# Shorter unread matmuls in 19 elimination steps, the first four updates of X finished in PSUM, and an earlier memset

**Profile.** The page is one execution under the profiler, slowest core; times in us unless marked ns, Lnnn a source line. Parts: engine busy times, 40 slices in busy tenths (PEclk is TensorE's granted clock), DMA queues, the critical chain, the costliest instruction groups (busy, mean ns, idle before and its releaser), DMA issues.

```text
span 470.6 us, 11337 instructions
## 1 busy us (share of the span) xinstructions
PE 429.0 (91%) x4617; PEld 274.5 (58%) x4617; DVE 287.5 (61%) x808; ACT 221.8 (47%) x459; POOL 89.2 (19%) x108
## 2 busy tenths in 40 slices
PE   8999999999959999899968888877689999999987
PEld 4666655565636666666645665566434665656554
DVE  3698844576674644667737666567878555644422
ACT  3245533242037979687777677523256241421200
POOL 5059999950000000000000000013500000000000
PEclk9999999999979999899959899999969999999999
DMA  6996000000000000000000000000000000000011
GB/s 171 316 296 187 3 4 1 2 2 2 0 0 1 1 2 2 3 1 3 1 5 3 5 4 3 3 0 1 2 1 1 13 23 16 26 13 27 15 37 39
DMA packets 7785, 14.55 MB, mean 31 GB/s; under 512 B 2541, under 2 KB 6098, under 8 KB 7607
## 3 DMA queue, kind: packets, MB, share of 16 engines
q1 hardware_dynamic: 7732, 13.82, 9.8%
HBM read 11.37 MB, written 2.38 MB: 29 GB/s over the span
## 4 chain that ended last, share of the span: by engine, by line
PE 73%; DVE 12%; ACT 9%; issue 5%; ACTq 0%; DVEq 0%
PE psum L886 12%; PE psum L470 12%; PE psum L904 12%; PE psum L737 6%; PE psum L570 3%; DVE MX L1273 2%; PE psum L812 2%; PE psum L723 2%; ACT scratch L998 2%; PE psum L662 2%; PE psum L642 2%; ACT big L1030 2%; PE psum L582 2%; PE psum L687 2%; PE psum L526 1%
## 5 line engine op out<-in xcount | busy, mean ns | idle before, releaser
L886 PE MATMUL psum<-scratch,W 128*128 128x512 f16 (+1 forms) x252 | 60.9, 393 | 2.3 <-DVE scratch L1268 2.3
L470 PE MATMUL psum<-ident 128*128 128x320 f32 (+2 forms) x156 | 59.9, 472 | 0.0
L737 PE MATMUL psum<-WQ,scratch 128*128 128x288 f16 (+1 forms) x336 | 51.3, 297 | 5.0 <-DVE scratch L1279 5.0
L904 PE MATMUL psum<-W,big 128*128 128x288 f16 x432 | 55.7, 286 | 0.0
L464 POOL TENSOR_TENSOR X<-X,big 128x288 f32<-128x288 f32 x16 | 12.6, 794 | 225.4 <-DVE big L1388 224.2
L1108 ACT ACTIVATE big<-psum 128x512 f32<-128x512 f32 x36 | 21.5, 599 | 68.5 <-PE psum L886 68.4
L904 PEld LDWEIGHTS psum<-W,big 128*128 128x128 f16 x432 | 41.0, 98 | 13.7 <-issue 3.8
L1273 DVE TENSOR_REDUCE MX<-psum 128x8 f32<-128x1024 f32 x32 | 39.0, 1219 | 15.7 <-PE psum L687 15.2
L998 ACT ACTIVATE scratch<-psum,MOD 128x512 f32<-128x512 f32 (+3 forms) x48 | 34.2, 773 | 20.3 <-PE psum L662 7.3
L886 PEld LDWEIGHTS psum<-scratch,W 128*128 128x128 f16 (+1 forms) x252 | 25.3, 101 | 30.1 <-issue 3.7
L1412 DVE TENSOR_SCALAR big<-big 128x512 f16<-128x512 f32 x36 | 15.3, 424 | 44.1 <-ACT big L1108 44.0
(11 more groups left out here) (209 smaller groups left out, 767.3 us busy)
## 6 DMA issues: line engine op xcount, KB each, us to landing
X<-in_x_dram SPq DMA_DIRECT2D x4, 576.0 KB, 15.7
out_dram<-big SPq DMA_DIRECT2D x16, 144.0 KB, 1.7
big<-in_L_cond_W_dram SPq DMA_DIRECT2D x1, 2268.0 KB
big<-in_L_cond_ada_w_dram SPq DMA_DIRECT2D x2, 864.0 KB, 18.6
stage<-in_L_cond_fc_w_dram SPq DMA_DIRECT2D x1, 1296.0 KB
big<-in_L_cond_fc_w_dram SPq DMA_DIRECT2D x1, 1152.0 KB
stage<-in_L_cond_qkv_w_dram SPq DMA_DIRECT2D x1, 864.0 KB
big<-in_L_cond_fc_w_dram SPq DMA_DIRECT2D x3, 144.0 KB
```

The source lines that it names most:

```text
L470: pe.matmul(out[:, 0:cols], left, left[:, 0:1].broadcast_to([P, cols]), start=True, stop=True)
L737: mm = pe.matmul(UB[gu % 2][:, 0:D], HT[0:r, n % 2, a_, P * a:P * a + P], WQ[0:r, w_, D * w:D * w + D], start=(p_ == 0), stop=(p_ == 6))
L886: mm = pe.matmul(FB[idx % 3], W1[0:r, w_, P * m:P * m + P], HT[0:r, n % 2, a_, :], start=(p_ == 0), stop=(p_ == 6))
L904: mm = pe.matmul(YB[t % 2][:, 0:D], g[:, a_, f, cols], W2[:, w_, f, :], start=False, stop=(f == NF - 1 and w_ == 1))
```

**Timings so far.**

- median of three runs: 472.64 us
- profiled execution, its own time: 472.34 us
- span of its profile: 470.6 us
- busy share: TensorE, VectorE, ScalarE, GpSimd: 91%, 61%, 47%, 19%
- TensorE clock granted, 20 to 130 us: 1.00 of full speed
- the same, 134 to 136 us, 136 to 140 us, 140 to 142 us, 142 to 144 us: 0.61, 0.50, 0.69, 1.00
- TensorE busy in 132 to 134, 134 to 136, 136 to 138 us: 0.64, 0.00, 0.41 of 2 us

**Task.**

```python
def _L0_cond_ref(x, cond, P, W, b):            # x (2, 1024, 288), P (288, 64)
    U, _ = jnp.linalg.qr(P)
    R = _rotation(cond, W, b)                  # expm of a skew matrix (64, 64) made from silu(cond) @ W.T + b
    z = jnp.einsum('btn,nd->btd', x, U)
    z_rot = jnp.einsum('btd,bde->bte', z, R)
    return x + jnp.einsum('btd,nd->btn', z_rot - z, U)

def _L1_cond_ref(x, c, ...):                   # a transformer block, 16 heads, MLP of 4 * 288
    ada = jax.nn.silu(c) @ ada_w + ada_b
    shift_msa, scale_msa, gate_msa, shift_mlp, scale_mlp, gate_mlp = jnp.split(ada, 6, axis=1)
    x = x + gate_msa[:, None, :] * _attention(_modulate(_layernorm(x), shift_msa, scale_msa), ...)
    return x + gate_mlp[:, None, :] * _mlp(_modulate(_layernorm(x), shift_mlp, scale_mlp), ...)
```

**Change tried.** In the steps 4 to 6 and in those that carry a piece of `ada` or of ZT (34 to 49), the unread matmul has 192 columns instead of 320. In all steps the exponential's matmuls come ahead of it. Two unread matmuls after the elimination give way to identity matmuls that put X into PSUM; the delta of the first four tiles adds to it there, ScalarE copies the sum to X, and VectorE takes only its statistics. Three unread matmuls follow the fourth delta, and the six ahead of `turn(0)` are gone. `turn` waits for each tile of a normalised chunk rather than for the whole. `ones_rows` moves on VectorE from behind the tiles 6 and 7 to ahead of the first `split`.

```diff
--- before.py
+++ after.py
@@ -215,6 +215,7 @@
         MISC = bank[7]
         TWOP, BELOW, IIP, ROTP = MISC[R:P, 0:R], MISC[:, 2 * R:3 * R + 2], bank[2][:, 0:2 * R], bank[5]
         UPPER, LOWER = slice(0, R), slice(R, P)
+        XB = [bank[2], bank[3], bank[7], bank[4]]
         BRP = SPREAD[1][0:WROWS, D:D + WTILES]
 
 
@@ -231,15 +232,17 @@
             pieces += [(n, p_) for p_ in range({"P'": 6, "mod": 3}.get(w, 4 if w[0] == "a" else 6 if w[1] == 3 else 4))]
         last_piece = {n: i for i, (n, _) in enumerate(pieces)}
         ROWS_AT = 4
-        PRELUDE, KEEP = 2, 320
+        PRELUDE, KEEP, SHORT = 2, 320, 192
         LAG = 2
         EXP_AT = 44
-        piece_at, k, room = [], 7, 2
+        piece_at, k, room, full = [], 7, 2, set(range(ROWS_AT, ROWS_AT + 3))
         for n, _ in pieces:
             alone = work[n] == "ada 0" or work[n] in ((0, 3), (1, 3))
             if alone and room == 1:
                 k += 1
             piece_at.append(k)
+            if alone:
+                full.add(k)
             room -= 1
             if alone or not room:
                 k, room = k + 1, 2
@@ -581,10 +584,10 @@
                     pe.wait_ge(a_sign, j + 1)
                     pe.matmul(out, SG[LOWER, j:j + 1].broadcast_to([R, R]), GA[LOWER, k:R + k + 1],
                               start=False, stop=True).then_inc(a_row, 1)
-                if k < R:
-                    clock(EXPM if k < EXP_AT else SPREAD[1], ident[:, :], KEEP)
                 if 0 <= k - EXP_AT - 2 < NEXP:
                     exp_step(k - EXP_AT - 2)
+                if k < R:
+                    clock(EXPM if k < EXP_AT else SPREAD[1], ident[:, :], SHORT if k in full else KEEP)
                 for i, (n, p_) in enumerate(pieces):
                     if piece_at[i] == k:
                         filler(n, p_)
@@ -605,6 +608,14 @@
                     skew_matrix()
 
 
+            def kept(t):
+
+                if t == 1:
+                    pe.wait_ge(fill_done, FG)
+                if t == 3:
+                    pe.wait_ge(fill_done, FG + 1)
+                pe.matmul(XB[t][:, 0:D], ident[:, :], X[:, t, :], start=True, stop=False)
+
             for p_ in range(3):
                 filler(FG, p_)
             pe.wait_ge(basis, 2)
@@ -620,34 +631,31 @@
                 g = slice(R * b, R * b + R)
                 mm = pe.matmul(ROTP[g, 0:R], T1[g, :], V2[g, :], start=True, stop=True)
             mm.then_inc(rot_psum, 1)
-            clock(SPREAD[0], ident[:, :], 3 * R)
+            kept(0)
             pe.wait_ge(rot_sb, 2)
             for b in range(B):
                 g = slice(R * b, R * b + R)
                 mm = pe.matmul(PIV[0][g, 0:D], NTs[g, :], PT2[g, :], start=True, stop=True)
             mm.then_inc(rot_psum, 1)
-            clock(SPREAD[0], ident[:, :], KEEP)
+            kept(1)
             pe.wait_ge(rot_sb, 3)
-            pe.wait_ge(fill_done, FG)
 
             def delta(t):
 
-                if t == FG % 2:
-                    pe.wait_ge(fill_done, FG + 1)
-
-                if t >= 2:
-                    pe.wait_ge(x_rot, t - 1)
+                if t == TPC:
+                    pe.wait_ge(bn_s, 2 * TPC)
+                if t >= TPC:
+                    pe.wait_ge(x_rot, max(t - 1, TPC))
                 b, a = divmod(t, 8)
                 g = slice(R * b, R * b + R)
-                pe.matmul(FILL[t % 2][:, 0:D], ZT[g, P * a:P * a + P], ROT[g, :], start=True, stop=True).then_inc(delta_ready, 1)
+                out = XB[t] if t < TPC else FILL[t % 2]
+                pe.matmul(out[:, 0:D], ZT[g, P * a:P * a + P], ROT[g, :], start=t >= TPC, stop=True).then_inc(delta_ready, 1)
 
             def turn(n, blocks=(0, 1, 2)):
 
                 attended = NCH <= n < 2 * NCH
                 if attended:
                     pe.wait_ge(o_norm, 8 * ((n - NCH) // 2 + 1))
-                else:
-                    pe.wait_ge(xn_ready, modulated(n) + 1)
                 for b in blocks:
                     r0, k = BLK[b]
                     idx = 3 * n + b
@@ -658,6 +666,10 @@
                     for j in range(TPC):
                         cols = slice(P * j, P * j + P)
                         rows = 96 if b == 2 else P
+                        if b == 0 and not attended:
+                            pe.wait_ge(xn_main, TPC * modulated(n) + j + 1)
+                        if b == 2 and not attended:
+                            pe.wait_ge(xn_ready, modulated(n) + 1)
                         if n < NCH:
                             mm = pe.matmul(f[0:rows, cols], XN[:, n % 2, j, r0:r0 + rows], order[:, :], start=True, stop=True)
                             continue
@@ -738,11 +750,15 @@
                                    start=(p_ == 0), stop=(p_ == 6))
                 mm.then_inc(qk_ready, 1)
 
-            for t in range(TPC + 2):
+            for t in range(TPC):
+                if t >= 2:
+                    kept(t)
                 delta(t)
-                clock(SPREAD[0], ident[:, :], 2 * P)
-            for _ in range(6):
-                clock(SPREAD[0], ident[:, :], 2 * P)
+            for _ in range(3):
+                clock(PIV[1], ident[:, :], 2 * P)
+            for t in range(TPC, TPC + 2):
+                delta(t)
+                clock(PIV[1], ident[:, :], 2 * P)
             turn(0)
             for t in range(TPC + 2, 2 * TPC):
                 delta(t)
@@ -1029,6 +1045,9 @@
                 else:
                     act.copy(columns(QKT[pr // 4][:, w, :], 16 * (pr % 4), q), src.rearrange("p (h v m) -> p h v m", h=4, v=16)).then_inc(col_done, 1)
 
+            for t in range(TPC):
+                act.wait_ge(delta_ready, t + 1)
+                act.copy(X[:, t, :], XB[t][:, 0:D]).then_inc(x_rot, 1)
             norm_root(0)
             turn_out(0, 0)
             norm_root(1)
@@ -1292,16 +1311,17 @@
                     stat(0, t)
 
             for t in range(TPC):
-                rotated(t)
+                dve.wait_ge(x_rot, t + 1)
+                stat(0, t)
             norm_scales(0)
             dve.wait_ge(fill_done, FG)
             source(0, 0)
             for t in range(TPC, TPC + 2):
                 rotated(t)
+            ones_rows(0)
             split(0)
             for t in range(TPC + 2, 2 * TPC):
                 rotated(t)
-            ones_rows(0)
             norm_scales(1)
             source(1, 0)
             def low(gu):
```

**Predicted.** TensorE's own stream was taken to set the period of elimination steps with ZT. 4.0 - 0.3 + 4.7 = 8.4 us, less some 1 us for the clock, left 7.4 us: 465.2 us, range 462.8 to 468.3 us.

**Outcome.** The kernel now needs 2.3% less time.

The kernel after takes 462.0 us (462.08 and 461.96) where the kernel before takes 472.6: the ratio is 0.977, with a 95% interval of 0.975 to 0.979. That is 10.6 us less by the times and 10.2 by the spans of the two profiles, 470.6 and 460.4 us. The profiled execution of the kernel after took 462.08 us. Executions more than 1.5% above the fastest of their kernel (481.7 and 488.1 us here, and up to 499.5 us in the experiments) are left out of every comparison of times.

The account below looks back on a forecast made before the run.

Parts of the forecast that it names:

- 0.21 us from each of 19 steps, 4.0 us: Elimination: unread matmuls of 192 columns take 0.53 us, not 0.74 us at 320, saving 4.0 us over 19 steps.
- Putting the exponential ahead costs 0.3 us: Elimination: the reordering shortens nothing and may expose weight loads in steps with no other work; 0.3 us charged.
- starts about 2 us earlier: Behind the elimination: fewer unread matmuls, additions in PSUM and tile-wise waits start `turn(0)` about 2 us before 127.77 us.
- The memset and the half-speed stretch: First QKV units: VectorE's low half about 3 us earlier, 14 half-clock matmuls done by then; third unit 4.7 us earlier.
- The half-speed stretch moves onto work that bounds, and gives back some 1 us: TensorE's holes before chunk 1 is turned: if the clock falls there, some 1 us is lost in the mean.
- way to the other side: Reordering adds 0.2 us in 18 steps, half clock takes the second gain: about 474 us; slower by over 0.2%: chance 0.02.

Follow-up runs that it names:

- the second gain alone: Kernel after with the elimination as in the kernel before (320 columns in all steps, exponential behind the unread matmul): ratio 0.988; 466.6, 466.8 and 469.6 us.

**Why the prediction had the two gains and came out too small.**

The kernel became 10.2 us shorter by the spans (470.6 to 460.4 us) and 10.6 by the times (462.0 us; the profiled execution of the kernel before was 0.3 us under its median). The prediction was 7.4 us and 465.2, with a range from 462.8. **The main cause is the sum of two gains that hardly touch each other:** an elimination that takes 4.3 us less, of which 3.9 us are the shorter unread matmuls in 19 steps bound by TensorE, and a way from the elimination to the third QKV unit (the third group of seven QKV matmuls) that is 5.1 us shorter. With the second gain alone the kernel took 466.6 and 466.8 us where no more of it was lost to the clock, 6.0 and 5.8 us under the kernel before, and the first gain makes the remaining 4.7.

- **"0.21 us from each of 19 steps, 4.0 us": right, with 3.9.** In the 15 of these steps that carry no part of the exponential the period shrinks by 0.21 us each. In the other four the shorter matmul is told from the new order by the kernel before with the new order alone: it gives 0.21 us in three and 0.08 us in one.
- **"Putting the exponential ahead costs 0.3 us": wrong in sign.** In steps that carry other work it saves 0.15 us (2.19 to 2.04 us, measured with this edit alone), and 0.25 to 0.29 in two. There the exponential's small matmuls run in between the pivot's last ones, as the trace shows. In bare steps it costs 0.05 or 0.10 us: the exponential's matmuls start only when VectorE's last output is there (100.46 behind 100.41 us in one step), and the unread matmul with its 128 rows stands right ahead of the pivot's. With this edit alone the elimination became 0.3 us shorter, 0.6 better than forecast. Another 0.3 us of lead was there before the first step (7.01 against 6.74 us), ahead of anything that the change touches. That part is luck: the point lies between 6.68 and 7.10 us in the six traces whose first steps ran at full speed.
- **"turn(0)", the turning of chunk 0 on TensorE, "starts about 2 us earlier" by its own stretch: right, 2.3 us.** 1.0 us of it is the addition in PSUM: with the addition back on VectorE chunk 0 was normalised 1.05 us later, and the third QKV unit came 1.04 us later. The whole time does not show it, as that kernel took 460.9 to 463.7 us. The other 1.2 us go with the six unread matmuls that are gone and the waits by tile. No run took these apart; an estimate from the two traces gives the first 0.8 and the second 0.45 us. Before, the chunk was ready at 126.98 us, and the turning started at 127.77, behind the unread matmuls; after, it started at 120.89 us, ahead of the chunk's last piece at 121.34.
- **The memset and the half-speed stretch: right in kind, 0.4 us better than forecast.** The memset's 1.03 us leave VectorE's queue ahead of the first QKV low half, whose lead over the kernel before grows from 6.9 us at `turn(0)` to 8.1. That is 3.5 us of its own where about 3 were forecast. The first 14 QKV matmuls, which had spent 3.52 us at half clock and so held the third unit until 142.80 us, took 1.90 us and were long done. The third unit's lead is 9.7 us, 5.1 beyond the elimination's, against 4.7 forecast.
- **"The half-speed stretch moves onto work that bounds, and gives back some 1 us": the step that failed most.** The mechanism exists, but this kernel did not show it: the granted clock stayed at 1.00 from 124 to 150 us, and nothing was given back. With only the memset moved in the kernel before, TensorE waited 3.25 us for chunk 1, the clock fell, and a lead of 2.5 us at the third unit was a lag of 0.6 us at the fifth; that kernel took 471.7 to 472.9 us, or 468.9 and 470.0 in two executions. With the second gain alone it was 469.6 us in the execution that had the fall in its trace, and 466.6 and 466.8 in two others. An execution has the fall or does not, and the prediction's figure lay between. That the kernel after was spared it, in both executions that count, may be luck.
- **Behind the third unit the prediction expected nothing; 0.5 us more came.** From 150 us on TensorE spent 27.3 us at half clock before and 23.9 us after; two stretches of 10 us each became 7, and one of 3 became 7. That this gave the 0.5 us was not shown.

These add up: 7.4 forecast + 0.9 in the elimination and its start (4.6 us of lead behind it, where 3.7 were forecast) + 0.4 + 1.0 + 0.5 = 10.2 us. All four misses went the same way, and the range was too narrow below for that.

The prediction's way to the other side, about 474 us, does not come out of its own terms: 0.2 us in each of 18 steps is 3.6 us, and with 4.0 us gained and the second gain lost that makes 472.2 us. The order cost at most 0.10 us in a step, and no fall of the clock took the second gain in the kernel after.

Open: what the late memset alone would cost in the kernel after. Put back behind tiles 6 and 7 on VectorE, it made the kernel 462.6 and 463.7 us, 0.6 to 1.7 us more, where 2.9 were expected if the clock fell and 1.1 if not. With unread matmuls in TensorE's wait for it the third QKV unit came 1.2 us later. Open too is whether the kernel after ever has the fall behind its wait for chunk 1. With that wait filled by unread matmuls it took 461.7, 462.0 and 462.1 us, no better than without.

**What to carry to other kernels.**

Where an engine's own stream sets the period of a loop, shorter filler (here unread matmuls) shortens the period, until the chain of another engine sets it. Read the bound of each kind of step by itself: the same reordering that saved 0.15 us in full steps cost up to 0.10 us in bare ones. Look first for instructions that stand on a queue behind work they don't need, like the memset here. A wait of TensorE that moves instead of vanishing may bring a fall of the clock with it, as it did in three kernels here and not in a fourth: forecast the case with the fall and the one without, not their mean.

**What the runs showed of the hardware that was not expected.**

The same wait can be followed by a fall of TensorE's clock or not. In three kernels TensorE waited 1.99 us for chunk 1, behind the same kind of work and the same earlier waits to 0.07 us. With the second gain alone, and with the first four tiles of X added on VectorE, the clock fell to 0.50, 2.0 and 1.3 us after the wait's end; in the kernel after it stayed at 1.00. The Trainium skill, "TensorE: Matmul & The Clock Gate", Part 1, says that the hardware's observation of TensorE's activity is free-running and does not begin anew with a kernel, which is why the point at which the clock rises after a start varies from run to run. The three traces agree with that rule, as it would let the same wait fall differently in each; no run here shows the observation itself.

Such a fall cost 2.5 to 2.8 us at once but could cost less by the end. With X added on VectorE the second turn was 3.85 us behind the kernel after and the end 0.6 us, both at a mean clock of 0.974. The stretch of 3.4 us at half clock that the kernel after has near 183 us was absent there, and one near 252 us was 3.4 us long instead of 6.8.

The record of the granted clock can read 1.00 while TensorE's durations are those of half speed. Two profiled executions (a kernel with the late memset and TensorE kept busy, and the kernel before with the exponential's matmuls ahead) lost 6 us by the seventh step of the elimination. Their two unread matmuls of 320 columns took 1.43 us there, with 1.00 on record. The same two take 0.81 us at full clock, and 1.44 us in another trace where the record reads 0.50. No run here tells why the half speed lasted longer in these executions.
